# Five groups of idle matmuls at early waits of TensorE in a decoder-layer kernel

### What does this kernel compute?

```python
x = x + attn(layernorm(x))            # 16 heads of 16, 4 key/value heads, RoPE, causal, RMS norm on the output
x = x + xattn(layernorm(x), ctx)      # RMS-normed q and k, biases
h = layernorm(x)                      # softmax over 8 experts, the best 2
x = x + sum_e weight_e * (silu(h @ gate_e.T) * (h @ up_e.T)) @ down_e.T + shared(h)
```

### What does the change do?

Five steps, `warm0` to `warm4`, enter the plan of TensorE, with 16, 7, 18, 6 and 12 matmuls in the order of the list `WARM` (so `warm3` has 6 and `warm4` has 12). Each matmul has 128 rows, 512 columns and bf16 operands, and writes bank `Y`, which nobody reads before `D` starts it anew. The first three groups multiply zeros, for which VectorE first sets one slot of `prob` to zero; the last two multiply the identity with itself repeated four times. Where nothing else is shown the lists are only wrapped anew.

```diff
+        warm0.0 ln0_T.0 warm1.0 qkv0.0 qkv1.0 warm2.0 self_Tk.0 self_T0.0 self_T1.0 self_T2.0 self_T3.0 self_m0.0 self_m1.0 self_m2.0 self_m3.0
...
+        self_m15.0 ctx_k.0 self_nm0.0 ctx_v.0 warm3.0 self_nm1.0 self_s0.0 self_s1.0 self_s2.0 self_s3.0 self_s4.0 self_s5.0 self_s6.0 self_s7.0
...
+        self_m5.1 self_m6.1 self_m7.1 self_m8.1 ctx_T0.0 ctx_T1.0 ctx_T2.0 ctx_T3.0 qkv0.2 self_m9.1 self_m10.1 qkv1.2 warm4.0 self_nm0.1 ctx_k.1
...
+WARM = (16, 7, 18, 6, 12)
...
-        cross_const, pool_const = sem("cross_const"), sem("pool_const")
+        cross_const, pool_const, warm_ready = sem("cross_const"), sem("pool_const"), sem("warm_ready")
...
+            V.memset(prob[:, 0], 0.0).then_inc(warm_ready, 1)
             program("vector", {
...
+            def warm(b, n):
+
+                if n == 0:
+                    e.wait_ge(warm_ready, 1)
+                nothing = prob[:, 0].bitcast(BF16)
+                lhs, rhs = (nothing[:, 0:P], nothing[:, 0:2 * S]) if n < 3 else (identb[:], identb[:].unsqueeze(1).to_broadcast([P, 4, P]))
+                for _ in range(WARM[n]):
+                    e.matmul(Y[:], lhs, rhs, start=True, stop=True, skip_group_check=True)
+
             program("tensor", {
+                "warm": warm,
```

More of the change, by code:

```diff
@@ new lines @@
+        self_m4.0 ln0_T.1 self_m5.0 self_m6.0 self_m7.0 self_m8.0 self_m9.0 qkv0.1 self_m10.0 self_m11.0 self_m12.0 self_m13.0 qkv1.1 self_m14.0
+        self_m15.0 ctx_k.0 self_nm0.0 ctx_v.0 warm3.0 self_nm1.0 self_s0.0 self_s1.0 self_s2.0 self_s3.0 self_s4.0 self_s5.0 self_s6.0 self_s7.0
+        self_s8.0 self_v0.0 self_s9.0 self_s10.0 self_s11.0 self_s12.0 self_s13.0 self_v1.0 self_s14.0 self_s15.0 self_v2.0 self_v3.0 self_o0.0
+        self_o1.0 self_T0.1 self_T1.1 self_Tk.1 self_T2.1 self_y.0 self_T3.1 self_m0.1 self_m1.1 self_m2.1 self_m3.1 ln0_T.2 self_proj.0 self_m4.1
@@ new lines @@
+        self_m5.1 self_m6.1 self_m7.1 self_m8.1 ctx_T0.0 ctx_T1.0 ctx_T2.0 ctx_T3.0 qkv0.2 self_m9.1 self_m10.1 qkv1.2 warm4.0 self_nm0.1 ctx_k.1
+        ln1_T.0 self_m11.1 self_m12.1 self_s0.1 self_m13.1 self_m14.1 xq.0 self_m15.1 self_s1.1 self_s2.1 self_s3.1 self_s4.1 self_s5.1 self_s6.1
+        self_s7.1 self_nm1.1 self_v0.1 self_s8.1 self_s9.1 self_s10.1 self_s11.1 self_s12.1 self_v1.1 x_T0.0 x_T1.0 x_T2.0 x_m0.0 x_m1.0 x_m2.0 x_m3.0
+        x_m4.0 self_v2.1 x_m5.0 x_m6.0 x_m7.0 x_m8.0 x_m9.0 x_m10.0 self_s13.1 x_m11.0 self_s14.1 self_s15.1 x_T3.0 self_Tk.2 self_v3.1 x_nm0.0
@@ new lines @@
+        x_m12.0 x_m13.0 x_m14.0 x_m15.0 self_o0.1 self_o1.1 x_s0.0 x_s1.0 x_s2.0 x_s3.0 x_s4.0 x_s5.0 x_s6.0 x_s7.0 self_T0.2 x_nm1.0 x_v0.0 self_y.1
+        self_T1.2 self_m0.2 self_m1.2 self_m2.2 x_v1.0 x_s8.0 x_s9.0 x_s10.0 x_s11.0 self_proj.1 x_s12.0 x_s13.0 x_s14.0 x_s15.0 x_v2.0 self_T2.2
+        self_T3.2 self_m3.2 self_m4.2 self_m5.2 x_v3.0 ln0_T.3 self_m6.2 self_m7.2 self_m8.2 x_o0.0 x_o1.0 self_m9.2 ctx_v.1 x_y.0 qkv0.3 qkv1.3
+        ctx_k.2 self_m10.2 self_nm0.2 x_proj.0 ctx_T0.1 ctx_T1.1 ln1_T.1 ctx_T2.1 ctx_T3.1 xq.1 self_m11.2 ln2_T.0 self_m12.2 self_m13.2 self_s0.2
@@ new lines @@
+        self_m14.2 self_m15.2 self_s1.2 self_s2.2 self_s3.2 self_s4.2 self_s5.2 F0.0 self_s6.2 F1.0 gl.0 F2.0 F3.0 x_T0.1 self_s7.2 x_T1.1 self_nm1.2
+        D0.0 x_m0.1 D1.0 x_m1.1 x_m2.1 self_v0.2 D2.0 x_m3.1 x_m4.1 x_m5.1 x_m6.1 x_m7.1 self_v1.2 self_s8.2 self_s9.2 self_s10.2 self_s11.2 x_T2.1
+        self_s12.2 self_s13.2 self_s14.2 self_v2.2 x_m8.1 x_m9.1 x_m10.1 x_m11.1 self_s15.2 self_Tk.3 x_T3.1 x_nm0.1 self_v3.2 x_m12.1 x_m13.1 x_m14.1
+        x_m15.1 self_o0.2 self_o1.2 x_s0.1 x_s1.1 x_s2.1 x_s3.1 self_T0.3 x_s4.1 x_s5.1 x_nm1.1 x_v0.1 self_m0.3 x_s6.1 self_m1.3 self_m2.3 self_y.2
@@ new lines @@
+        self_m3.3 x_s7.1 self_T1.3 x_s8.1 x_s9.1 x_v1.1 x_s10.1 self_m4.3 self_proj.2 self_m5.3 self_m6.3 self_m7.3 x_s11.1 self_T2.3 cpt.0 x_s12.1
+        x_s13.1 x_v2.1 self_m8.3 self_m9.3 self_nm0.3 self_m10.3 cb0.0 F4.0 self_m11.3 cb1.0 cb2.0 cb3.0 cb4.0 F5.0 D3.0 F6.0 D4.0 x_s14.1 x_s15.1
+        self_T3.3 F7.0 self_s0.3 x_v3.1 self_s1.3 F8.0 x_o0.1 x_o1.1 self_s2.3 F9.0 self_s3.3 x_y.1 self_s4.3 ctx_T0.2 ctx_T1.2 ctx_T2.2 ctx_T3.2
+        self_s5.3 x_proj.1 self_s6.3 self_s7.3 self_v0.3 D5.0 D6.0 ln1_T.2 self_v1.3 self_m12.3 self_m13.3 D7.0 xq.2 D8.0 self_m14.3 self_m15.3 F10.0
@@ new lines @@
+        F11.0 D9.0 self_nm1.3 cb5.0 F12.0 F13.0 ln2_T.1 x_T0.2 x_T1.2 self_s8.3 self_s9.3 x_m0.2 D10.0 x_m1.2 x_m2.2 x_m3.2 x_m4.2 x_m5.2 D11.0 x_m6.2
+        x_m7.2 D12.0 self_s10.3 self_s11.3 self_s12.3 x_T2.2 self_s13.3 self_v2.3 x_m8.2 x_m9.2 x_m10.2 x_m11.2 self_s14.3 self_s15.3 x_T3.2 x_nm0.2
+        D13.0 self_v3.3 x_m12.2 x_m13.2 x_m14.2 x_m15.2 ctx_v.2 self_o0.3 self_o1.3 x_s0.2 x_s1.2 F0.1 x_s2.2 x_s3.2 x_s4.2 x_s5.2 ctx_k.3 x_s6.2
+        x_s7.2 self_y.3 x_v0.2 D0.1 x_nm1.2 gl.1 F1.1 self_proj.3 x_s8.2 x_s9.2 F2.1 x_s10.2 x_s11.2 x_s12.2 x_v1.2 F3.1 x_s13.2 x_s14.2 x_s15.2
@@ new lines @@
+        x_v2.2 cpt.1 ctx_T0.3 D1.1 D2.1 x_v3.2 cb0.1 cb1.1 F4.1 x_o0.2 x_o1.2 ln1_T.3 F5.1 x_y.2 xq.3 F6.1 F7.1 x_proj.2 D3.1 D4.1 ctx_T1.3 ctx_T2.3
+        ctx_T3.3 D5.1 cb2.1 F8.1 D6.1 cb3.1 F9.1 x_T0.3 x_T1.3 x_T2.3 x_T3.3 x_m0.3 x_m1.3 x_m2.3 x_m3.3 F10.1 x_m4.3 x_m5.3 x_m6.3 F11.1 x_m7.3
+        x_m8.3 x_m9.3 cb4.1 D7.1 cb5.1 D8.1 x_m10.3 x_m11.3 F12.1 x_nm0.3 F13.1 x_m12.3 ln2_T.2 ctx_v.3 D9.1 x_m13.3 F0.2 x_m14.3 x_m15.3 x_s0.3 D10.1
+        x_s1.3 x_s2.3 x_s3.3 x_s4.3 D11.1 x_s5.3 x_s6.3 x_nm1.3 x_v0.3 x_s7.3 D12.1 gl.2 F1.2 x_s8.3 x_s9.3 x_s10.3 x_s11.3 x_s12.3 x_v1.3 x_s13.3
@@ L74 @@
+        D13.1 x_s14.3 x_s15.3 x_v2.3 D0.2 cpt.2 F2.2 x_v3.3 F3.2 x_o0.3 x_o1.3 D1.2 cb0.2 F4.2 x_y.3 F5.2 cb1.2 F6.2 x_proj.3 F7.2 D2.2 D3.2 cb2.2
+        F8.2 F9.2 D4.2 D5.2 cb3.2 F10.2 F11.2 D6.2 cb4.2 F12.2 F13.2 ln2_T.3 D7.2 D8.2 cb5.2 F0.3 F1.3 gl.3 D9.2 D10.2 F2.3 D11.2 D12.2 F3.3 cpt.3
+        D13.2 cb0.3 F4.3 D0.3 D1.3 F5.3 D2.3 cb1.3 F6.3 D3.3 F7.3 D4.3 cb2.3 F8.3 D5.3 D6.3 F9.3 D7.3 cb3.3 cb4.3 F10.3 D8.3 F11.3 D9.3 F12.3 D10.3
+        F13.3 D11.3 cb5.3 D12.3 D13.3""",
     "vector": """
```

### Where does the old version spend its time?

The page is one execution under the profiler, slowest core; times in us unless marked ns, Lnnn a source line. Parts: engine busy times, 40 slices in busy tenths (PEclk is TensorE's granted clock), DMA queues, the critical chain, the costliest instruction groups (busy, mean ns, idle before and its releaser), DMA issues.

```text
span 363.7 us, 8349 instructions
## 1 busy us (share of the span) xinstructions
PE 324.4 (89%) x3108; PEld 276.7 (76%) x3108; DVE 267.6 (74%) x723; ACT 207.0 (57%) x449; POOL 172.8 (48%) x242
## 2 busy tenths in 40 slices
PE   1487879488899799999999999999999999999994
PEld 0386658365578688767899988889988789998993
DVE  2569769978959999997288998877888746267432
ACT  2451897168996474684774747844816733344441
POOL 5665588754744603112546513455324324544663
PEclk9879899799999999999999999999999999999999
DMA  8222322331300100000000000000000000000000
GB/s 241 106 87 86 99 80 66 115 96 46 95 23 2 30 2 4 3 2 3 2 2 1 3 4 31 1 3 3 2 1 3 31 1 3 0 2 30 2 2 29
DMA packets 9051, 12.17 MB, mean 33 GB/s; under 512 B 1468, under 2 KB 7324, under 8 KB 9012
## 3 DMA queue, kind: packets, MB, share of 16 engines
q1 hardware_dynamic: 7392, 9.48, 8.5%
q10 hardware_dynamic: 1620, 2.17, 1.9%
HBM read 10.40 MB, written 1.05 MB: 31 GB/s over the span
## 4 chain that ended last, share of the span: by engine, by line
PE 73%; DVE 15%; POOL 4%; ACT 3%; issue 2%; DMA 2%; SPq 0%; POOLq 0%; ACTq 0%; DVEq 0%
PE bank L961 31%; PE bank L1180 10%; PE bank L1103 7%; PE bank L1016 5%; DVE mx L781 3%; PE bank L1045 3%; PE bank L984 2%; PE bank L1074 2%; PE bank L1080 2%; PE bank L1167 2%; PE bank L1081 2%; PE bank L1115 2%; PE bank L1076 2%; DMA stage<-in_w_attn 1%; PE bank L1033 1%
## 5 line engine op out<-in xcount | busy, mean ns | idle before, releaser
L559 ACT ACTIVATE prob<-bank 128x384 f32<-128x384 f32 (+1 forms) x128 | 62.3, 548 | 21.6 <-PE bank L1077 12.4
L657 POOL TENSOR_TENSOR act_l<-stage,act_h 128x256 fp32r<-128x256 f32 (+1 forms) x56 | 40.9, 736 | 48.9 <-ACT act_h L592 48.9
L663 POOL TENSOR_TENSOR stage<-stage 128x256 f32<-128x256 f32 x44 | 32.8, 746 | 38.7 <-DVE stage L931 28.3
L926 DVE SCALAR_TENSOR_TENSOR stage<-stage,bank 128x256 f32<-128x256 f32 (+1 forms) x56 | 23.2, 415 | 34.3 <-ACT stage L578 34.1
L783 DVE TENSOR_REDUCE mx<-bank 128x2 f32<-128x512 f32 x64 | 40.2, 677 | 1.5 <-PE bank L1045 1.4
L592 ACT CAST act_h<-stage 128x256 fp32r<-128x256 f32 (+1 forms) x56 | 22.6, 406 | 29.9 <-POOL stage L663 15.8
L1180 PE MATMUL bank<-wd_h,act_h 128*128 128x256 f32 (+1 forms) x112 | 33.8, 302 | 1.7 <-POOL act_l L657 1.7
L961 PE MATMUL bank<-fT_h,wg_h 128*128 128x256 f32 (+1 forms) x112 | 34.9, 312 | 0.1
L578 ACT ACTIVATE stage<-bank 128x256 f32<-128x256 f32 (+1 forms) x56 | 21.4, 386 | 23.7 <-PE bank L961 14.8
L781 DVE TENSOR_REDUCE mx<-bank 128x3 f32<-128x384 f32 x64 | 32.2, 548 | 3.6 <-PE bank L1035 3.5
L1180 PE MATMUL bank<-wd_l,act_h 128*128 128x256 f32 (+1 forms) x112 | 31.6, 282 | 0.0
(11 more groups left out here) (185 smaller groups left out, 1010.8 us busy)
## 6 DMA issues: line engine op xcount, KB each, us to landing
stage<-in_wg SPq DMA_DIRECT2D x4, 442.0 KB, 3.4
stage<-in_wu SPq DMA_DIRECT2D x4, 440.0 KB, 3.3
stage<-in_wd SPq DMA_DIRECT2D x4, 384.0 KB, 3.2
x_res<-in_x SPq DMA_DIRECT2D x4, 256.0 KB, 6.0
rot<-in_ctxT ACTq DMA_DIRECT2D x4, 256.0 KB, 2.7
out<-x_res SPq DMA_DIRECT2D x4, 256.0 KB, 2.1
rows<-in_rows ACTq DMA_DIRECT2D x1, 896.0 KB, 8.2
stage<-in_w_attn SPq DMA_DIRECT2D x1, 384.0 KB, 5.4
```

The costliest lines, as they stand in the source:

```text
L559: A.activation(prob[:, prob_turn[kind + "_s", b, h], 0:width], banks[kind + "_s", b, h][:, 0:width], ACT.Exp, scale=HD ** -0.5)\
L657: L.tensor_tensor(act_p[1][0:r, m % 2], act[0:r, m % 2], act_p[0][0:r, m % 2], ALU.subtract).then_inc(al_ready.sem, 1)
L663: L.tensor_tensor(act[:, n % 2], act[:, n % 2], cb[:, c // 2 % 2, c % 2 * S:(c % 2 + 1) * S], ALU.mult).then_inc(fc_ready.sem, 1)
L926: V.scalar_tensor_tensor(part, part, 1.0, g, ALU.add, ALU.mult).then_inc(fa_ready.sem, 1)
```

### How fast was the old version?

| what | value |
|---|---|
| time, median of 3 runs | 365.27 us (365.08 to 365.71) |
| profiled execution, its own time | 365.54 us |
| its span | 363.7 us |
| mean granted TensorE clock | 0.977 |
| busy: PE, VectorE, ScalarE, GpSimd | 89%, 74%, 57%, 48% |
| chain that ended last, by engine | PE 73%, DVE 15%, POOL 4%, ACT 3% |

### Did it help?

Run time went down by 1.0%.

| | before | after |
|---|---|---|
| time, median | 364.89 us (6 runs, 363.36 to 365.71) | 360.67 us (6 runs, 359.76 to 362.63) |
| ratio to before, 95% interval | | 0.9895 (0.9857 to 0.9934) |
| profiled execution, its own time and its span | 365.54, 363.7 us | 360.09, 358.3 us |
| busy PE, DVE, ACT, POOL | 89%, 74%, 57%, 48% | 94%, 74%, 58%, 48% |
| mean granted clock | 0.977 | 0.985 |

The kernel became about 1% faster, 3.8 us by the ratio (0.0105 x 365) and 4.2 us by the medians. The two profiled executions differ by 5.4 us of span: each is one execution out of a spread of 2 to 3 us, so the traces tell where time moved and the ratio tells how much it is worth.

The account below looks back on a forecast made before the run. Early on, a chain between TensorE, VectorE and GpSimd binds, its matmuls at half clock after waits. Gains of 1.2 + 1.7 + 0.7 + 1.0 = 4.6 us, counted as 3.8, give 361.5 us, range 359.0 to 364.6.

Parts of the forecast that it names:

- the first qkv products: Early in the program: if the clock stays up, these products end about 1.2 us sooner, passed on to the transposes.
- the transposes: After the first qkv products: could end 1.7 us sooner still, with part of their halving taken back by VectorE's copies.
- the scores around 38 us: Around 38 us: half clock delays the first values by about 1 us, of which 0.7 us was counted as gain.
- the stretch around 70 us: Around 70 us: some 2.4 us could be regained; the group fills about half the wait, so 1 us was counted.
- what GpSimd would absorb: Later in the kernel: weight loading and splitting keeps its own pace and absorbs some, so 3.8 of 4.6 us was counted.
- The way to the other side: First group: clock does not rise, groups overrun their waits, qkv products and transposes 2 us later each; about 368.5 us, slower 0.08.

Follow-up runs that it names:

- run 24: Not a label but a count: the unchanged kernel before, run 24 times beside the first four experiments, median 364.61 us.
- the first four experiments: Whole change with `WARM` cut to (1, 1, 1, 1, 1), (16, 7, 18, 1, 1), (1, 1, 1, 6, 12), (16, 7, 1, 6, 12): ratios to before 1.0013, 0.9889, 0.9996, 0.9913.

### Why the prediction came out right, and which of its steps did not

The prediction was 361.5 us, in a range of 359.0 to 364.6 us; 360.67 us were measured, against 364.89 us before (ratio 0.9895, interval 0.9857 to 0.9934).

**The main cause.** The first three groups of added matmuls fill TensorE's waits in the first 16 us, so that its clock is already at 2.4 GHz when the first qkv products come and is still there when the 40 transposes come. With these three groups whole and the other two cut to one matmul each the ratio was 0.9889 (0.9856 to 0.9922), as much as with all five. With one matmul in every group it was 1.0013 (0.9982 to 1.0044), so neither the new steps nor the order gives anything. The Trainium skill states the direction of this in "TensorE: Matmul & The Clock Gate", section "What's actually happening": the idle state is the throttled one, and activity lifts it; by that, work that computes nothing can pay, and these runs agree.

**Two terms held in the traces.** The prediction counted 1.2 us for the first qkv products and 1.7 us for the transposes after VectorE had taken back a part. TensorE gained 1.23 us over the products, which came 0.17 instead of 0.32 us apart. It gained another 1.6 us to the qkv products of batch 1 (1.92 us to the first score maximum, of which VectorE took back 0.34 us). The first two groups alone gave a ratio of 0.9967, 1.2 us.

**The two late terms.** The prediction counted 0.7 us for the scores around 38 us and 1.0 us for the stretch around 70 us, and put them down to the fourth and the fifth group. The traces of the kernels before and after show 0.8 and 0.81 us there. The first did not need its owner: with the fourth and fifth groups cut to one matmul each the clock stayed at its full level through 36 to 48 us all the same. For the second the traces lean to its owner: from 63.5 to 75.35 us TensorE gained 0.7 to 1.6 us in the three kernels with the fifth group whole, and with it cut to one matmul nothing in three kernels and 0.9 us in one. (The wait ahead of that stretch, over 5 us in the prediction, is one of 4.50 us and one of 0.62 us with two matmuls between.) In time neither shows. Three groups gave as much as five, within intervals that reach 1.2 us and more to either side, and the fourth and fifth groups by themselves gave a ratio of 0.9996 (0.9970 to 1.0022), which excludes the 1.7 us counted for both (0.9953). In the trace of that last kernel the clock is held at both places, and then a half clock that is not there before appears at 80 us and takes back 1.5 of 3.1 us. The whole change also has a half clock that was not there before, at 44 us; it cost 1.6 us at the transposes there, of which 1.3 us had come back by 51 us, 1.0 of it a wait for VectorE that the kernel before has there and the kernel after has not.

**The step that failed: what GpSimd would absorb.** The prediction took 0.8 us off its sum of 4.6 us, because the loading and splitting of weights on GpSimd would keep its own pace. It did not: the traces of the kernels before and after are 5.64 us apart at 74.33 us and 5.53 us apart at 315 us, 0.1 us less, and GpSimd's last split of a weight piece, at 107.36 us before, begins 5.56 us sooner. Every engine works through a fixed order, and the splitting came earlier with the rest of it. The lists with shortened groups say the same: in each of those traces the distance at 90 us is still there at 315 us, to 0.03 us.

**That the sum came out is in part luck.** In this pair of traces the four terms come to 1.2 + 1.6 + 0.8 + 0.8 = 4.4 us, beside 4.6 us predicted. The half clock at 44 us took 0.3 us of that net, and 1.5 us came on top that the prediction did not know of. Of these, 0.5 us are weights that arrived earlier, which varies between executions: over the traces of all changed lists the first qkv product begins between 0.25 us later and 0.62 us earlier than before. The other 1.0 us came where a small VectorE operation met GpSimd's splitting later and lost 0.82 us less to it. The runs gained less than the traces, 3.8 us by the ratio or 4.2 us by the medians, since the profiled execution of the kernel before lay 0.65 us above its median and the one after 0.58 us below. The interval of the ratio, 2.4 to 5.2 us, would have held the sum of 4.6 us as well, so the time alone does not judge the 0.8 us; the traces do. The three terms other than that of 70 us, 1.2 + 1.7 + 0.7 = 3.6 us, stand beside 4.0 us (0.0111 x 365) with the first three groups alone.

**The way to the other side was there in part and cost nothing.** The prediction's rival was a clock that does not rise during the first group. It rose after about 5 us of it, when the distance between its matmuls fell from 0.43 to 0.22 us: the 16 matmuls lasted from 1.45 to 7.30 us and held up the first transposes by 0.63 us. But the qkv products wait for the split weights until 9.43 us, so that delay was off the path.

**What stays open.** The shares of the three early groups do not add up. The first two alone gave 1.2 us, the third alone nothing in time (0.9998, 0.9975 to 1.0021) though its transposes ran at full clock and the score maxima began 2.2 us sooner than with one matmul in each group, and the three together 4.0 us. Without the third but with all others the ratio was 0.9913 (0.9879 to 0.9947), which the interval does not set apart from the whole change. In the traces such gaps go with half clocks further on, near 38, 44, 70 and 80 us, that come, go or change length from one kernel to the next. They also differ from one execution to the next of the same kernel, as the mean granted clock of each shows. Of the 47 executions of the kernel before that stand beside the experiments, 19 have 0.972 to 0.974 and a median of 365.3 us, 13 have 0.977 to 0.981 and 362.9 us, and 15 have 0.985 to 0.991 and 364.4 us. With the first two groups alone, six executions have 0.973 to 0.976 and 363.55 to 364.66 us, six 0.978 to 0.983 and 361.45 to 362.97 us. So a ratio here is one between two mixtures, a higher mean clock is not always the shorter time, and one profile for each kernel cannot say which stretch makes the difference. Why the shares do not add up stays open.

### What carries over to other kernels?

Where a dependency chain leaves TensorE idle at the start, look at the distances between equal matmuls: if they are twice those found later, filling the wait ahead with matmuls into an unused bank can win the halved time of the work behind it, here 1% of the kernel. Fill the waits whose next matmuls set the chain, and measure groups by themselves and together: here three of the five gave as much as all, and one of the three alone gave nothing in time. A lead won in this program, with its fixed order on every engine, was kept from 90 to 315 us in every trace; look for a stretch that something outside such an order paces, by name, before taking anything off the sum.

### What did the runs show of the hardware?

The granted clock in the profile cannot be trusted before its first change. The kernel before shows 1.00 in the stretch

```profile
8.00:12.00 4.00, 2.05 (x6) 2.05 (x7) 1.57 (x6) 0.50 (x2) 2.66 (x3) 1.00 0.90 333
```

while its 384-column matmuls are 0.32 us apart, a column for each cycle of 1.2 GHz. The distances tell the clock there, the column of the profile does not. The Trainium skill, "TensorE: Matmul & The Clock Gate", section "Seeing it yourself", warns that the trace's clock events have been seen to be unreliable and wants them cross-checked; the 1.00 beside 0.32 us here bears that out.

Transposes by the identity do bring the clock up (`e.transpose` in the kernel, MATMUL in the profile). In the kernel before TensorE did nothing but 40 transposes from 18.90 to 23.14 us, and the matmuls behind them ran at full clock at once; with full clock ahead they are 0.06 us apart. The Trainium skill says in the same page's section "Part 4: PE-mode transpose" that the full clock does not engage for the transpose mode; if that is the mode of `e.transpose`, which the profile does not show, these rows say otherwise, and the measurement decides.

Matmuls of zeros bring it up too. After the change TensorE ran nothing but products of zeros from 1.45 us on, 0.43 us apart at first and 0.22 us apart from 6.4 us.

A VectorE operation on 8 values per partition lasted 1.94 us and 1.12 us where it fell into GpSimd's split of a weight piece, and 0.15 us where it did not (30.45 us before, 27.11 us after). It ended with GpSimd's operation each time.

The kernel before, run 24 times beside the first four experiments, lay between 361.84 and 366.34 us, a spread about as large as the gain.
